# Routing moved between the tiles of the last weighting, expert loads ordered behind the first row fetches, and tile steps reordered

**Trace summary.** One profiled execution on the slowest core, in us unless ns is written; L12 is line 12 of the kernel. 1 busy time (PEld: TensorE's weight loads), 2 busy tenths in 40 slices (PEclk: granted clock), 3 DMA queues, 4 the chain that ended last, 5 costly groups with the idle time before them and its releaser, 6 DMA issues. The chain is left out here.

```text
span 347.8 us, 5196 instructions
## 1 busy us (share of the span) xinstructions
PE 306.8 (88%) x1798; PEld 160.7 (46%) x1798; DVE 160.2 (46%) x364; ACT 90.3 (26%) x209; POOL 78.3 (23%) x84
## 2 busy tenths in 40 slices
PE   0997996999999989999899999999984999997882
PEld 0786663743544544354454355455431344442220
DVE  3205139605273856264585528285422235553241
ACT  1233120046212452421326322244010124221010
POOL 5000012760023300220700012351024035013102
PEclk9999999899999999999999999999998799999698
DMA  7999999999999795999887999727139950423100
GB/s 258 391 340 180 183 374 344 189 181 366 306 202 303 144 177 208 319 192 327 166 139 105 327 264 208 286 69 295 46 136 400 406 222 25 181 84 115 49 2 32
DMA packets 61364, 74.27 MB, mean 214 GB/s; under 512 B 3187, under 2 KB 40083, under 8 KB 60320
## 3 DMA queue, kind: packets, MB, share of 16 engines
q1 hardware_dynamic: 59792, 69.23, 76.2%
q0 software_dynamic: 1552, 4.78, 3.7%
HBM read 70.85 MB, written 3.67 MB: 214 GB/s over the span
## 5 line engine op out<-in xcount | busy, mean ns | idle before, releaser
L1238 PE MATMUL SC<-CT_sb,QC_sb 128*64 128x256 f32 x384 | 50.4, 389 | 3.7 <-DVE CT_sb L833 3.7
L1263 PE MATMUL ST<-CTX_sb,PR_sb 128*64 128x512 f32 (+1 forms) x208 | 48.0, 599 | 1.1 <-ACT PR_sb L343 1.1
L833 DVE STREAM_TRANSPOSE CT_sb<-FF_sb 128x1024 f32<-128x1024 f32 x36 | 42.4, 1219 | 9.3 <-DMA FF_sb<-ctx 7.7
L1238 PEld LDWEIGHTS SC<-CT_sb,QC_sb 128*64 128x64 f32 x384 | 24.7, 136 | 21.4 <-issue 8.9
L1163 PE MATMUL A<-AW_sb,normT_sb 128*128 128x512 f32 x64 | 29.2, 599 | 0.6 <-DVE normT_sb L904 0.6
L1263 PEld LDWEIGHTS ST<-CTX_sb,PR_sb 128*64 128x64 f32 (+1 forms) x208 | 14.0, 136 | 23.5 <-issue 22.7
L520 POOL TENSOR_TENSOR rn_sb<-ss_sb,nhalf_sb 128x16 f32<-128x16 f32 x4 | 11.7, 2915 | 40.0 <-DVE ss_sb L909 40.0
L1163 PEld LDWEIGHTS A<-AW_sb,normT_sb 128*128 128x128 f32 x64 | 11.8, 190 | 13.8 <-issue 12.7
L1156 PE MATMUL TR<-ident_sb,CTX_sb 128*128 128x128 f32 (+1 forms) x128 | 15.9, 266 | 1.3 <-DVE CT_sb L336 1.1
L1206 PE MATMUL A<-AO_sb,WQK_sb 128*128 128x128 f32 (+1 forms) x64 | 16.2, 413 | 0.7 <-ACT AO_sb L648 0.7
L1183 PE MATMUL A<-AW_sb,WQK_sb 128*128 128x256 f32 x64 | 16.1, 416 | 0.8 <-ACT AW_sb L632 0.8
(11 more groups left out here) (224 smaller groups left out, 449.8 us busy)
## 6 DMA issues: line engine op xcount, KB each, us to landing
CTX_sb<-ctx SPq DMA_DIRECT2D x24, 1024.0 KB, 10.0
FF_sb<-ctx SPq DMA_DIRECT2D x80, 128.0 KB, 7.3
FF_sb<-ctx SPq DMA_DIRECT2D x32, 256.0 KB, 8.4
CTX_sb<-wgu SPq DMA_DIRECT2D x4, 1024.0 KB, 11.8
CTX_sb<-wdn SPq DMA_DIRECT2D x5, 512.0 KB, 15.8
FF_sb<-wgu SPq DMA_DIRECT2D x2, 1024.0 KB, 6.7
rows<-XR_sb SPq DMA_DIRECT2D x3, 512.0 KB, 11.0
CTX_sb<-ctx SPq DMA_DIRECT2D x8, 130.0 KB
```

The lines of the kernel that those rows point to most:

```text
L833: v.transpose(ctxT[:, pos % 2, k, :, :].rearrange("p c (b r) -> p b c r", r=Q), split[:, k, at:at + BLOCKS, :].rearrange("p b (c r) -> p b ...
L1238: last = t_.matmul(out[q, :], (qcurP if split_group else qcur)[:, c, q], ctxT[:, pos % 2, k, c, 0:n], start=(c == 0), stop=(c == DC - 1))
L1263: last = t_.matmul(ST[q, :], probs[0:w, t, q], ctxb[0:w, k, t, :], start=(t == 0), stop=(t == KT - 1))
```

**Old kernel.**

| what | value |
|---|---|
| time, median of 3 runs | 348.14 us (347.43 to 349.3) |
| the profiled execution: its time, its span | 349.48 us, 347.8 us |
| TensorE (PE) busy | 306.8 us, 88% of the span |
| VectorE, ScalarE, GpSimd busy | 160.2, 90.3, 78.3 us |
| granted TensorE clock, 268 to 280, 320 to 325, 325 to 330 us | 0.74, 0.69, 0.62 |
| TensorE busy in 310 to 320, 320 to 330, 330 to 340 us | 7.46, 8.47, 7.88 us |

**Computes.**

```python
# x (8, 64, 512), ctx (8, 1601, 512), f32
x = x + cross_attention(layernorm(x), ctx, ctx)      # one head, Wq, Wk, Wv, biases
x = x + resonance_attention(layernorm(x))            # 16 heads of 32: normalised q and k, sigmoid, gates
# routed feed-forward: 512 rows, 8 experts, each row to one
h = layernorm(x); logits = h @ gate_w.T
sel, rw = argmax(logits), sigmoid(max(logits))
x = x + sum over e of [silu(xs @ w_gate[e].T) * (xs @ w_up[e].T)] @ w_down[e].T,  xs = h * (rw * (sel == e))
```

**Change tried.** The older pair's routing and rank run between the tiles of the last weighting's first chunk and behind it, and the search for the wide tiles' tokens inside its second chunk. The loads of experts 2 to 5 wait for the first two row fetches. `ENDING`, `LATE` and the loop over the narrow tiles have another order of steps, with a few products into a free bank (`keep_clock`) before the down products of tiles 3 and 5. The turned rows of tile 5 go to another bank, and ScalarE moves the turned rows of tiles 3 and 5. In the first pair the products for c stand between score groups, the reductions for the gates behind the shift, and the first two key loads of the second pair change places. The place where the products for c and `find_wide` stood before is left out of the diff below; both are deleted there.

```diff
@@ -48,6 +48,7 @@
 FIRST = Order((0, 4, 5, 6, 1, 2, 3), (1, 2, 3))
 NEXT = Order((1, 2, 0, 3, 4, 5, 6), (1, 2, 3, 4, 5))
+BIAS_AT = {8: (0, 2), 10: (2, 3), 12: (3, 4)}
 HEADS, HD = 16, 32
 HPC = P // HD
 THRESH, SHARP = 0.29514, 15.0
@@ -83,17 +84,19 @@
 BY_SUMS = {1: ("hnorm", "h"), 2: ("route",), 3: ("rank",)}
-LAST_SUMS = {0: ("hnorm", "h"), 1: ("route",), 2: ("rank",)}
+LAST_SUMS = {0: ("hnorm", "h", "route", "rank")}
+LAST_INNER = {(0, 1): ("route",), (0, 3): ("rank",)}
 _B, _L = PAIRS - 2, PAIRS - 1
-ENDING = ((0, "get"), (1, "get"), (_L, "sum"), (_L, "on"), (_L, "y"), (0, "xT"), (0, "up0"), (0, "up1"), (_L, "stats"), (_L, "norm"),
-          (2, "get"), (3, "get"), (_L, "a2"), (0, "act"), (1, "xT"), (_L, "q"), (0, "hT"), (_L, "graw"), (_L, "k"), (0, "down"),
+ENDING = ((0, "get"), (1, "get"), (_L, "sum"), (0, "xT"), (_L, "on"), (_L, "y"), (0, "up0"), (0, "up1"), (_L, "stats"), (_L, "norm"),
+          (2, "get"), (3, "get"), (_L, "a2"), (0, "act"), (1, "xT"), (_L, "q"), (_L, "graw"), (0, "hT"), (_L, "k"), (0, "down"),
           (_L, "v"), (_L, "kT"), (_L, "turn"), (1, "up0"), (_L, "align0"), (_L, "align1"), (1, "up1"), (_L, "bd"), (_L, "gT"),
-          (2, "xT"), (1, "act"), (_L, "col"), (1, "hT"), (_L, "o"), (_L, "hnorm"), (1, "down"), (_L, "h"), (2, "up0"),
-          (_L, "route"), (2, "up1"), (_L, "rank"), (3, "xT"), (3, "up0"), (2, "act"))
-LATE = ((2, "hT"), (2, "down"), (3, "up1"), (3, "act"), (3, "hT"), (3, "down"))
+          (2, "xT"), (1, "act"), (_L, "col"), (1, "hT"), (_L, "o"), (_L, "hnorm"), (3, "xT"), (_L, "h"), (1, "down"),
+          (_L, "route"), (2, "up0"), (_L, "rank"), (2, "up1"))
+LATE = ((2, "act"), (3, "up0"), (2, "hT"), (3, "up1"), (3, "act"), (2, "down"), (3, "hT"), (3, "down"))
 FFN_STEPS = ("get", "xT", "up0", "up1", "act", "hT", "down")
 LATE_WIDE = (2, 3)
-XT_BY_ACT = (0, 3)
+XT_BY_ACT = (3, 5)
+FILL = {(3, "down"): 2, (5, "down"): 2}
 ...
@@ -366,6 +370,12 @@
             def next_split(p):
+                if is_first(p):
+                    sp.wait_ge(s["keysT_made"], split_turned(0, 2))
+                    load_split(1, 0)
+                    sp.wait_ge(s["keysT_made"], split_turned(0, 3))
+                    load_split(1, 1)
+                    return
                 sp.wait_ge(s["keysT_made"], split_turned(p, order_of(p).split.index(3) + 1))
                 settle(sp)
                 load_split(p + 1, 1)
@@ -443,6 +453,8 @@
                 load_expert(e)
             store_rows(PAIRS - 2)
+            for f in range(2):
+                sp.wait_ge(s_got[f], 16)
             sp.wait_ge(s["pv_chunk"], NCH * PAIRS)
             for e in range(OWN, OWN + 4):
                 load_expert(e)
 ...
@@ -541,13 +553,14 @@
             pool.wait_ge(s["aq_in"], 16)
             pool.wait_ge(s["ak_in"], 16)
             for n in range(2 * DC):
+                if n == 2:
+                    pair_bias(0)
                 w = (awq, awk)[n // DC][:, n % DC, :].rearrange("p (h d) -> p h d", h=HEADS)
                 at = 2 * D + HD * (n // DC)
                 gv = rowv[:, at:at + HD].unsqueeze(1).to_broadcast([P, HEADS, HD])
                 if n >= 2:
                     pool.wait_ge(s["gred"], n - 1)
                 g.tensor_tensor((sq, kh)[n % 2][:, :].rearrange("p (h d) -> p h d", h=HEADS), w, gv, ALU.mult).then_inc(s["gmul"], 1)
-            pair_bias(0)
             pool.wait_ge(s["qk_made"], 2 * DC)
             g.memset(WQK[:], 0.0).then_inc(s["masks_zeroed"], 1)
@@ -787,9 +800,10 @@
             act.wait_ge(s["rounds_made"], 1)
             nr = act.value_load(rounds[0:1, 0:1], min_val=1, max_val=MAXR)
             with act.Fori(0, nr) as r:
+                routed(NT - 1, "xT", r)
                 for f in range(NW, NT):
-                    for step in ("act", "hT"):
-                        routed(f, step, r)
+                    routed(f, "act", r)
+                    routed(f, "hT", r)
         @block.vector
@@ -1023,17 +1037,21 @@
                     maximum(0, FIRST.max_at[u])
                 turn_split(0, FIRST.split_at(u))
                 move_keys(dve, v.tensor_copy, 0, 1, FIRST.tile(u))
-                for n in range(2 * (u - (2 * GROUPS - DC)), 2 * (u - (2 * GROUPS - DC)) + 2):
-                    if n >= 0:
-
-                        dve.wait_ge(s["gmul"], n + 1)
-                        at = HEADS * (n // DC)
-                        v.tensor_reduce(wgate[:, n % DC, at:at + HEADS], (sq, kh)[n % 2][:, :].rearrange("p (h d) -> p h d", h=HEADS),
-                                        AX.X, ALU.add).then_inc(s["gred"], 1)
             shift(0)
-            for c in range(1, NCH, 2):
-                move_numerators(dve, v.tensor_copy, 0, c)
-                turn_split(1, NEXT.groups[c // 2])
+            def gate_sums(m, n):
+                for i in range(m, n):
+                    dve.wait_ge(s["gmul"], i + 1)
+                    at = HEADS * (i // DC)
+                    v.tensor_reduce(wgate[:, i % DC, at:at + HEADS], (sq, kh)[i % 2][:, :].rearrange("p (h d) -> p h d", h=HEADS),
+                                    AX.X, ALU.add).then_inc(s["gred"], 1)
+
+            gate_sums(0, 2)
+            move_numerators(dve, v.tensor_copy, 0, 1)
+            gate_sums(2, 6)
+            turn_split(1, NEXT.groups[0])
+            gate_sums(6, 2 * DC)
+            move_numerators(dve, v.tensor_copy, 0, 3)
+            turn_split(1, NEXT.groups[1])
             def pair(p, by_scores, by_max, by_sums):
                 for u in range(2 * GROUPS):
@@ -1052,16 +1070,16 @@
                 for c in range(NCH):
                     if c % 2 == 0:
                         move_numerators(dve, v.tensor_copy, p, c + 1)
-                    for step in by_sums.get(c, ()):
-                        attention(p - 1, step)
-                    if is_last(p) and c == 1:
+                    if is_last(p) and c == 0:
                         dve.wait_ge(s["iota_made"], 2)
                         dve.wait_ge(s["slot_made"], _B)
                         for i in range(_B):
                             choose_wide(i)
-                    elif is_last(p) and c == 2:
+                    for step in by_sums.get(c, ()):
+                        attention(p - 1, step)
+                    if is_last(p) and c == 0:
                         wide_tokens()
-                    elif c == 1:
+                    elif c == 1 and not is_last(p):
                         for grp in NEXT.groups[:EARLY]:
                             turn_split(p + 1, grp)
@@ -1094,9 +1112,6 @@
                 if (n, step) == (_L, "kT"):
                     for i in range(_L):
                         choose(i)
-                elif (n, step) == (_L, "rank"):
-                    dve.wait_ge(s["slot_made"], PAIRS)
-                    choose(_L)
             link, n = linker("round_chain", 0)
@@ -1110,6 +1125,8 @@
                 link(v.tensor_reduce(tok[:, 2, :], token_bank.rearrange("p (i f) -> p f i", i=PAIRS), AX.X, ALU.add))
                 v.tensor_scalar(idxg[:], tok[:, 2, :], -1.0, 0.0, ALU.add, ALU.max).then_inc(s["idxg_made"], 1)
+            dve.wait_ge(s["slot_made"], PAIRS)
+            choose(_L)
             dve.wait_ge(s["tok_made"], 1)
             find_rows(link)
             assert n[0] == COUNT_LINKS
 ...
@@ -1119,25 +1136,21 @@
             nr = dve.value_load(rounds[0:1, 0:1], min_val=1, max_val=MAXR)
             with dve.Fori(0, nr) as r:
                 link, n = linker("round_chain", COUNT_LINKS + ROUND_LINKS * r)
+                routed(NW, "xT", link, r)
+                link(v.tensor_scalar(tok[:, 0, :], tok[:, 2, :], 0.0, 2.0 * B * S, ALU.is_equal, ALU.mult))
+                link(v.tensor_scalar(tok[:, 1, :], tok[:, 2, :], -1.0, None, ALU.add))
+                v.tensor_tensor(idxs[:], tok[:, 0, :], tok[:, 1, :], ALU.add).then_inc(s["idxs_made"], 1)
+                link(v.tensor_scalar(slot[:], slot[:], float(-NARROW), None, ALU.add))
+                routed(NW, "act", link, r)
+                for i in range(PAIRS):
+                    choose(i)
+                routed(NT - 1, "act", link, r)
+                routed(NW, "down", link, r)
                 for f in range(NW, NT):
-                    routed(f, "xT", link, r)
-                    if f == NW:
-                        link(v.tensor_scalar(tok[:, 0, :], tok[:, 2, :], 0.0, 2.0 * B * S, ALU.is_equal, ALU.mult))
-                        link(v.tensor_scalar(tok[:, 1, :], tok[:, 2, :], -1.0, None, ALU.add))
-                        v.tensor_tensor(idxs[:], tok[:, 0, :], tok[:, 1, :], ALU.add).then_inc(s["idxs_made"], 1)
-                        link(v.tensor_scalar(slot[:], slot[:], float(-NARROW), None, ALU.add))
-                for f in range(NW, NT):
-                    routed(f, "act", link, r)
-                    if f == NW:
-                        for i in range(PAIRS):
-                            choose(i)
-                    else:
-                        routed(f - 1, "down", link, r)
```

(91 more changed lines are left out.)

**Forecast.** TensorE, busy 88% of the span, was taken to bound the kernel, so only its waits could be won back: 3.3 + 5 + 4 + 0.7 = 13 us, less 0.5 us allowed, gave 335.6 us, range 331.5 to 340.5.

**Outcome.** New time over old: 0.9617, so faster.

The changed kernel takes 334.35 us (median of 4 runs, 333.73 to 335.75) beside 347.78 us for the kernel before in the same comparison: a ratio of 0.9617, 95% interval 0.9567 to 0.9668. The profiled execution has a span of 332.3 us; TensorE is busy for 301.6 us of it.

A forecast was written before the change was run, and what follows sets the result against it.

The forecast's parts named there:

- The row part: Last weighting: first two row fetches start near 252 us, the 4.2 us wait goes, first tile's transposes and copy hidden: 5 us.
- The cost in the weighting: Last weighting: TensorE's waits for the routing chain, which now sits inside it, were allowed 0.5 us.
- The first pair: First pair's scores: products for c put into 3.7 us of waits for transposed keys win about 3.3 us.
- The end: Wide and narrow tiles overlap: 3 us of waits for hact and 1 us for a narrow tile's turned rows go.
- The clock: With fewer gaps and filler products TensorE should keep its clock, as in the first narrow products: 0.7 us.
- The feared slowdown: Routing chain stalls the last weighting, older rows land late, other experts' products starve some 15 us: 350 us; slower 0.03.

**Why the prediction was right.**

**The main cause.** The time fell mainly because the rows of the first feed-forward tile no longer come late. Before, their fetches were issued just behind the start of 6 MB of expert loads (257.11 against 256.81 us) and took 10.5 us to land; TensorE stood idle for 4.2 us and then ran most of the tile's up products at half clock, in 6.47 us. With the search for the rows put early and the loads put behind the fetches, these take 5.2 us to land, TensorE no longer waits, the same products take 3.65 us, and the stretch from the last value projection to the last output projection fell from 40.77 to 33.35 us. With both measures undone in the changed kernel it was 40.83 us again, and the kernel took 340.62 us instead of 334.35. The new order of the end is the second cause: without it the changed kernel took 338.24 us.

**The row part: right in kind, short in size.** The prediction took 5 us for it: the 4.2 us wait, and the first tile's transposes and copy moved under other waits. The wait went, with the fetches issued at 249.55 us, where the prediction had them near 252. It missed the clock. With 36 products put into the idle time of the kernel before, the same up products took 3.65 us at a granted clock of 1.00 while the loads moved 411 GB/s, so the loads alone did not make them slow; with the idle time filled, 2.8 us of their 6.47 were gone, and these were left out. (The whole kernel won nothing by that filler, 349.31 us, as its 8.2 us were longer than the idle time.) The Trainium skill, in "TensorE: Matmul & The Clock Gate" (The HAM clock gate), says that the throttled clock is the default state and activity releases it; the 0.50 behind the 4.2 us of idleness, which is 1.2 of 2.4 GHz, agrees. The prediction also named two reasons, the earlier search and the order of the loads, without saying that one would do. Either is enough: the two waits that hold the loads back, put alone into the kernel before, brought the stretch to 34.25 us with the fetches issued no earlier (342.66 us in all), and the changed kernel without them took 33.34 us in it (332.15 us in all). In the four traces in which the loads were issued together with the fetches, these took 10.4 to 11.0 us to land, and 4.7 to 5.2 us in the other four. "DMA: Bandwidth & Descriptors" of the Trainium skill (Queues, rings and completion order) says that each DMA engine takes turns between the queues that have work for it; the longer times beside the loads agree, though no trace here shows the turns themselves.

**The cost in the weighting: right.** The prediction allowed 0.5 us for the older pair's routing between the tiles of the last weighting. From the start of the last weighting to that of the value projection it was 16.18 us before and 16.48 after.

**The first pair: the waits right, two terms left out.** The prediction took 3.3 us, for the products for c put into 3.7 us of waits for transposed keys. These waits fell to 0.2 us, and the query products that follow started 2.9 us earlier (62.88 us instead of 65.75). They also ran in 5.43 us instead of 7.10, as their clock, 0.75 before in that stretch, no longer fell; together the first weighting started 4.5 us earlier. By the last weighting 2.4 us were left in the profiled execution: the second pair waited 1.0 us for its context, and 1.1 us for VectorE, which had waited for keys. Neither the gain of clock nor this loss was in the prediction, and they nearly cancel. Over five traces with this part the last weighting started 1.7 to 4.1 us earlier than before, and with this part alone in the kernel before the median fell by 4.0 us, to 344.59 us.

**The end: right on the waits, with errors both ways.** Of the waits for hact, the activated values that the down products read, 3 us were to go, and 2.9 went. The 1 us of a narrow tile's wait for its turned rows did not go: the wait stands at 1.7 us, since the program lets the other narrow tile's transposes wait for the first one's copy although they have a bank of their own. Not counted were 1.4 us of waits of the down products for ScalarE's copies, which went too. So the predicted 4 us of waits stand beside 3.7 us at full clock: the stretch from the last output projection on took 45.67 us with the old order at a clock of 1.00, and 42.0 us after. The clock was put at 0.7 us; in the profiled execution of the kernel before, where the stretch took 48.01 us at a lowered clock, it was 2.3 us. With the end undone in the changed kernel this stretch was 47.01 us and the kernel took 338.24 us, 3.9 us more. What the few filler products in the end add was not tried by themselves.

**The feared slowdown did not come.** The prediction's strongest way to a slower kernel was that the expert loads, now held behind the fetches, come too late for their products. They start at 256.10 us, against 256.81 before, and no wait for them appears.

**The sum: near, with luck.** In the two traces the parts were 2.4, 7.4 and 6.0 us, less 0.3 in the weighting: 15.5 us, against 3.3, 5 and 4.7 us, less 0.5, in the prediction. The medians differ by 13.4 us only, of which 12.5 were predicted, as the profiled execution of the kernel before took 349.48 us, 1.7 us over its median, with the lowered clock in its end. By medians the rows undone cost 6.3 us, the end undone 3.9 us, and the first pair's part alone brought 4.0 us; the kernel before stood at 347.8 to 348.6 us beside them. Either way the row part was sized too small for want of its clock term. The other two lie within the spread of the executions: 3.3 us within 1.7 to 4.1, and 4.7 us within 3.7 to 6.0. That the sum came within 1 us of the medians' difference is thus partly luck.

**What to carry to other kernels.**

A small fetch that a chain waits for should not be issued together with large loads that nobody needs soon: hold the loads behind it, or issue it earlier; here one of the two was enough. An idle time of TensorE can cost more than itself: the 4.2 us here cost 7.0, as the products behind it ran for the most part at half clock. Look at the granted clock of the stretch after each long wait and put that into the sum. Small products can go into waits that are already there, but a gain early in a kernel counts only as far as the loads behind it come earlier too, as the second pair's wait for its context showed.

**What was not expected of the hardware.**

The clock falls at different places in executions of the same instructions. The products for c among the score groups ran at 1.00 in four traces of kernels that hold the first pair's part, and at 0.50 between 56 and 61 us in the fifth, that part alone in the kernel before. In that same trace the last value projection, ahead of the wait for the first rows, took 5.10 us instead of 3.70, with a clock of 0.71 in 256.5 to 261.5 us; just ahead TensorE had waited 0.91 and 0.67 us, as it had (0.92 and 0.68) in the kernel before, where the clock stayed at 1.00. What else brings the clock down stays open. The end in its old order varied from 45.67 to 48.01 us with the clock. A product of 128 by 128 in f32 on the identity costs 0.23 us here (36 in 8.2 us) where four transposes of that size take 0.60 us together.
